# Writing two register-counted loops of a one-core transformer kernel out as straight programs

## Chip, cores and metric

One core of a Trainium2 chip runs the whole kernel. The metric is device time in microseconds (us), measured from the first to the last instruction with what lies around it; lower is better. The kernel before takes 4834.38 us, the median of three runs (4830.77 to 4835.53).

## The reference

The input is 32 batch elements of 512 tokens with 256 values, float32. The reference computes two feed-forward parts around an attention part:

```python
x = x + 0.5 * ffn(layernorm(x))
x = x + window_attention(layernorm(x))   # which adds its own input once more
x = x + 0.5 * ffn(layernorm(x))
```

`window_attention` has 16 heads of 16 values; a token sees the tokens at most 128 places away. `ffn` is a mixture of experts: every token goes through a shared SwiGLU (256 to 512 to 256) and through one of 32 routed SwiGLU experts of the same size, chosen by the largest router logit.

## The kernel before, in words

The kernel is written engine by engine. In each part every engine has its own program, and the engines meet only at semaphores: an instruction, or a bare wait before it, holds its engine until a counter has reached a value. What stands behind a waiting instruction on the same engine waits too. So the order of the work is the order in which each engine's program is written.

The parts follow each other with a barrier between them: `lead_ffn` (tiles named `f1r`), `shared_ffn` (`f1s`), `routed_ffn` (`f1e`), `attention` (`at`), and again `lead_ffn` (`f2r`), `shared_ffn` (`f2s`), `routed_ffn` (`f2e`) and a last `shared_ffn` (`f2t`). Matrix products at full precision are made of three products of rounded halves ("hi" and "lo").

**Attention** (line 1475) takes one batch element (512 tokens) at a time and works ahead: while batch b is finished, the projections of b+1 and the layer norm of b+2 are made. A batch is 16 steps, four groups of heads by four tiles of 128 queries. In a step:

- PE makes scores into `psS` (L2164), and then the same products turned, with each query's negated maximum added as two extra rows, into `psT` (L2179, L2182); it sums values into `psC` (L2194).
- DVE masks `psS` and takes the maxima (`maxima`, L2043) into `nmax`.
- PE turns the maxima (L2113), ACT and DVE split them into `mT_hi` (L1895) and `mT_lo` (L1992), and SP sends both by DMA into the extra rows of `q_st` (`maxima_in`, L1777). The first turned product of the next group waits for that transfer.
- ACT takes exponentials of `psT` into `probT` (L1921, L1924), and POOL cuts the window's edges (L1851, L1855).

The smaller products of a batch ("jobs": turning the normalised input L2122, projections L2103, turning the context L2117 and L2139, the output) are put at fixed steps by the table `SLOTS`. They share two PSUM banks, so a job waits until the job before it in its bank has been read. The second turn of the normalised input stands behind the split of the first maxima of the next batch (`mT_lo`), in the same bank.

Every engine's batches are run by `each_batch` (L1729): batches 0 and 1 written out, then a loop of 13 passes with two batches in each (batches 2 to 27; two, because buffers alternate), then batches 28 to 31 written out. In the loop the batch number is a register, so the values waited for and some places are computed in registers; in the written-out batches they are constants.

**The shared part** `shared_ffn` (line 649) takes a chunk of 512 tokens at a time through the three products of the SwiGLU (L1135, L1120) and the turning of the next chunk (L1107). `each_chunk` (L765) writes out the first 6 chunks (`ALONE`), loops over pairs, and writes out the last two. `f1s` has 24 chunks (16 of them in the loop), `f2s` and `f2t` 12 each (4 in the loop). PE always uses it; DVE uses it in `f1s` and `f2s`, ACT in `f2t`. The other engines have these chunks written out already. `lead_ffn` has no loop at this size, and the loops of `routed_ffn`, whose number of tiles depends on the data, are not touched.

Of the kernel before, what the change touches and what calls it, by code (L numbers as in the profile page):

```python
# [69 lines left out]
def positive(value):  # L70

    return not isinstance(value, int) or value > 0
# [576 lines left out]
def shared_ffn(nc, s, tag, x_d, xn_d, y_d, first, count, sw_hi, sw_lo, tokens, place, ident, ones_bf, scatter=None, gather=None):  # L649
# [4 lines left out]
    with ExitStack() as ctx:  # L654
# [10 lines left out]

        J, KD, D, KI, CH, E, NTL = s.J, s.KD, s.D, s.KI, s.CH, s.E, s.NTL
        PART = 16
        ALONE = 6
        GT = 8
        GROUPS = s.NTL // GT  # L670
        OTHERS = [c for c in range(s.NCH) if not first <= c < first + count]
# [92 lines left out]

        def each_chunk(eng, body):  # L765

            for c in range(ALONE):
                body(c, c % 2, c // 2)
            pairs = count // 2 - 1
            with eng.Fori(ALONE // 2, pairs) as i:  # L770
                for u in range(2):
                    body(2 * i + u, u, i)
            for c in range(2 * pairs, count):
                body(c, c % 2, c // 2)

        def is_last(c):
            return isinstance(c, int) and c == count - 1

        def rows_at(slot):

            def until(n):
                return min(s.NTL, (n * s.NTL + KI * SENDING - 1) // (KI * SENDING))

            return range(until(slot), until(slot + 1))
# [8 lines left out]
        def others_at(c):  # L793

            def until(n):
                return min(len(OTHERS), max(0, n - 1) * len(OTHERS) // (count - 1))

            return range(until(c), until(c + 1))

        with nc.Block() as block:  # L800
# [106 lines left out]
            @block.scalar  # L907
            def _(act):
                def hi_of(c, u):
                    act.wait_ge(t_ok, c + 1)  # L910
                    if positive(KI * c - KI):
                        act.wait_ge(gu_ps, KI * c - KI)
                    for k in range(KD):
                        last = act.copy(xT_hi[u][:, k, :], psT[k][:])  # L914
                    last.then_inc(hi_ok, 1)

                def scale_row(t):
                    u, i = t // GT % 2, t // GT // 2
                    if t % GT == 0:
                        act.wait_ge(source_in[u], 16 * i + 16)  # L920
                        if i:
                            act.wait_ge(sent[u], 16 * GT * i)
                    act.mul(scaled[u][:, t % GT, :], source[u][:, t % GT, :], score[:, t:t + 1]).then_inc(scaled_ok, 1)  # L923

                def slices(c, u, i):
                    for m in range(KI):
                        act.wait_ge(g_ps, KI * c + m + 1)
                        if positive(KI * c + m - 1):
                            act.wait_ge(h_ok, KI * c + m - 1)
                        act.activation(act_g[m % 2][:], psG[m % 2][:], ACT.Silu).then_inc(act_ok, 1)  # L930
                        act.wait_ge(h_ok, KI * c + m + 1)
                        if m == 0 and positive(J * c - J):
                            act.wait_ge(o_ps, J * c - J)
                        act.copy(h_hi[u][:, m, :], h[m % 2][:]).then_inc(hhi_ok, 1)  # L934
                        if m == 1 and not is_last(c):
                            hi_of(c + 1, 1 - u)
                        if scatter:
                            for t in rows_at(KI * c + m):
                                scale_row(t)

                if scatter:
                    act.activation(score[:], tokens.top_logit[:], ACT.Sigmoid).then_inc(score_ok, 1)
                    act.wait_ge(score_ok, 1)
                hi_of(0, 0)
                if scatter:
                    for c in range(count):
                        slices(c, c % 2, c // 2)
                else:
                    each_chunk(act, slices)

            @block.vector
            def _(dve):
                def lo_of(c, u):
                    dve.wait_ge(hi_ok, c + 1)
                    for k in range(KD):
                        last = dve.tensor_tensor(xT_lo[u][:, k, :], psT[k][:], xT_hi[u][:, k, :].bitcast(F32), ALU.subtract)  # L956
                    last.then_inc(lo_ok, 1)

                def add_own(c, u, i):

                    dve.wait_ge(x_in[u], 16 * i + 16)
                    dve.wait_ge(own_in[u], 16 * J * i + 16 * J)
                    dve.tensor_tensor(own[u][:], own[u][:], x[u][:], ALU.add).then_inc(own_ok, 1)

                def add_other(n):
                    u, i = n % RING, n // RING
                    dve.wait_ge(other_y_in[u], 16 * i + 16)
                    dve.wait_ge(other_in[u], 16 * J * i + 16 * J)
                    dve.tensor_tensor(other[u][:], other[u][:], other_y[u][:], ALU.add).then_inc(other_ok, 1)  # L969

                def add(c, j, u, i):

                    dve.wait_ge(o_ps, J * c + j + 1)
                    if j == 0:
                        if scatter:
                            dve.wait_ge(x_in[u], 16 * i + 16)
                        else:
                            dve.wait_ge(own_ok, c + 1)
                        if positive(i):
                            dve.wait_ge(y_out[u], 16 * i)  # L980
                    dve.scalar_tensor_tensor(y[u][:, j, :], psO[j % 2][:, 0:D], 0.5, (x if scatter else own)[u][:, j, :],  # L981
                                             ALU.mult, ALU.add).then_inc(y_ok, 1)
# [62 lines left out]
                def place_slot(c, m):  # L1045

                    if c < 2 and (c, m) != (0, 0):
                        places(KI * c + m)
                    elif (c, m) == (2, 0):
                        ranks_of_experts()  # L1050
                    elif (c, m) == (2, 2):
                        own_of_experts()
                    elif (c, m) == (3, 0):
                        flags_of_tiles()
                    elif (c, m) == (3, 2):
                        counts_of_quads()
                    elif (c, m) == (3, 3):
                        tables()

                def slices(c, u, i):  # L1060

                    for m in range(KI):
                        dve.wait_ge(act_ok, KI * c + m + 1)
                        dve.wait_ge(gu_ps, KI * c + m + 1)
                        if positive(KI * c + m - 1):
                            dve.wait_ge(hlo_ok, KI * c + m - 1)  # L1066
                        dve.tensor_tensor(h[m % 2][:], act_g[m % 2][:], psU[m % 2][:], ALU.mult).then_inc(h_ok, 1)  # L1067
                        dve.wait_ge(hhi_ok, KI * c + m + 1)
                        dve.tensor_tensor(h_lo[u][:, m, :], h[m % 2][:], h_hi[u][:, m, :].bitcast(F32),  # L1069
                                          ALU.subtract).then_inc(hlo_ok, 1)  # L1070
                        if m == 1 and not is_last(c):
                            lo_of(c + 1, 1 - u)
                        if positive(c):
                            for j in DOWN_AT.get(m, ()):
                                add(c - 1, j, 1 - u, i - 1 + u)
                        if m == 2 and gather:
                            for n in others_at(c):
                                add_other(n)
                        if m == 3 and gather:
                            add_own(c, u, i)  # L1080
                        if scatter and isinstance(c, int):
                            place_slot(c, m)

                if scatter:
                    first_places()
                    places(0)
                lo_of(0, 0)
                if scatter:
                    each_chunk(dve, slices)
                    dve.wait_ge(tables_ok, 4)  # L1090
                else:
                    for c in range(count):
                        slices(c, c % 2, c // 2)
                for j in range(J):
                    add(count - 1, j, (count - 1) % 2, (count - 1) // 2)

# [378 lines left out]
def attention(nc, s, y_d, routed_d, out_d, stack_d, w_inT, b_in, w_outT, b_out, place, ident):  # L1475
# [4 lines left out]
    with ExitStack() as ctx:  # L1480
# [11 lines left out]
        J, KD, D, B, T, H, HD = s.J, s.KD, s.D, s.B, s.T, s.H, s.HD  # L1492
# [235 lines left out]

        def each_batch(eng, body):  # L1729

            body(0, 0)
            body(1, 1)
            with eng.Fori(1, B // 2 - 2) as i:
                for v in range(2):
                    body(2 * i + v, v)
            for b in range(B - 4, B):
                body(b, b % 2)

        with nc.Block() as block:
# [628 lines left out]
```

## Time and profile before

| | |
|---|---|
| median of three runs | 4834.38 us |
| the profiled execution, its own time | 4834.61 us |
| its span, first to last instruction | 4833.1 us |
| PE busy | 4453.8 us (92%) |
| DVE busy | 2787.8 us (58%) |
| POOL busy | 2297.0 us (48%) |
| ACT busy | 2085.3 us (43%) |
| mean granted TensorE clock | 0.963 of full speed |

The profile shows one execution. Times run from the start of the span. PE is TensorE's matmuls and PEld its weight loads, which overlap; DVE is VectorE, ACT ScalarE, POOL GpSimd, SP the engine that issues most DMAs (its queue is SPq). "Idle before" is the time in which an engine did nothing before an instruction, with what ended it: another engine's work, a DMA, or "issue", where the engine waited for nothing that the profile shows. Register operations and branches are not counted as work. DMA queues of the kind "instruction" carry the program's own code to the engines. By the stages' own names, `f1r` and `f1s` end at about 725 us, `f1e` at about 1480 us, attention at about 3290 us, and the rest is the second feed-forward part.

### The profile page before, as it was taken

The numbers are of one execution on the slowest core, as the hardware profiler recorded it, in microseconds if no ns is written. First come the engines' busy times: TensorE is split into PE (matmuls) and PEld (weight loads), VectorE is DVE, ScalarE is ACT, GpSimd is POOL, SyncE is SP. The second block draws the span as 40 slices with busy tenths as digits, with TensorE's granted clock in tenths as the row PEclk, the third lists the DMA queues.
The fourth block names the chain that finished last, engine by engine and source line by source line (L and its number), as shares of the span: only waits on it lengthen the run. The fifth ranks groups of instructions, "written<-read, shape, count | busy, mean of one in ns | idle before, by whom it ended". The sixth has DMA issues, their size and how long they took to land. (4 is left out here: it accounts for less than half of the span.)

```text
span 4833.1 us, 101155 instructions
## 1 busy us (share of the span) xinstructions
PE 4453.8 (92%) x28094; PEld 3585.5 (74%) x28095; DVE 2787.8 (58%) x8521; ACT 2085.3 (43%) x4288; POOL 2297.0 (48%) x2451
## 2 busy tenths in 40 slices
PE   7889997999995999999999999997889799999998
PEld 6778886888884666666666666665778688888777
DVE  7864442333335777777777777876865333333355
ACT  3345432333332555555555555553335333333332
POOL 3444305455553555545554455543436535544355
PEclk9999999999997999999999999998989899999999
DMA  7766523343333545445554455543547533433277
GB/s 231 258 208 221 166 74 124 117 132 118 131 104 104 148 144 148 144 145 146 148 149 136 145 145 146 153 120 127 166 144 249 177 110 120 137 124 118 73 242 229
DMA packets 531016, 727.79 MB, mean 151 GB/s; under 512 B 43600, under 2 KB 390224, under 8 KB 530768
## 3 DMA queue, kind: packets, MB, share of 16 engines
q1 hardware_dynamic: 478544, 557.25, 37.7%
q0 software_dynamic: 52224, 167.82, 10.4%
q8 instruction: 85, 1.39, 0.1%
q14 instruction: 163, 1.34, 0.1%
HBM read 430.77 MB, written 292.03 MB: 150 GB/s over the span
## 5 line engine op out<-in xcount | busy, mean ns | idle before, releaser
L2043 DVE CUSTOM_DVE_ANT_0 at_masked<-at_psS,at_beyond 128x256 f32<-128x256 f32 (+1 forms) x2048 | 911.6, 484 | 345.1 <-PE at_psS L2164 301.2
L1924 ACT ACTIVATE at_probT<-at_psT 128x384 f32<-128x384 f32 x1024 | 455.2, 490 | 277.3 <-PE at_psT L2182 275.1
L1921 ACT ACTIVATE at_probT<-at_psT 128x512 f32<-128x512 f32 x512 | 305.9, 598 | 463.3 <-PE at_psT L2179 463.3
L2164 PE MATMUL at_psS<-at_k_st,at_q_st 96*128 96x256 f32 (+1 forms) x2048 | 487.3, 320 | 8.8 <-DMA at_q_st<-stack_d 5.3
L1851 POOL TENSOR_SCALAR_AFFINE_SELECT at_probT<-at_probT 128x512 f32<-128x512 f32 x384 | 246.3, 642 | 486.8 <-ACT at_probT L1924 386.9
L2164 PEld LDWEIGHTS at_psS<-at_k_st,at_q_st 96*128 96x128 f32 x2048 | 394.5, 197 | 47.1 <-DVE at_nmax L2043 14.2
L2182 PE MATMUL at_psT<-at_q_st,at_k_st 98*128 98x384 f32 x1024 | 394.0, 386 | 8.1 <-ACT at_probT L1924 7.3
L2194 PE MATMUL at_psC<-at_probT,at_v_col 128*32 128x256 f32 (+1 forms) x4096 | 389.8, 453 | 5.0 <-POOL at_probT L1855 1.4
L1855 POOL TENSOR_SCALAR_AFFINE_SELECT at_probT<-at_probT 128x512 f32<-128x512 f32 x384 | 244.4, 636 | 246.7 <-ACT at_probT L1921 246.7
L2182 PEld LDWEIGHTS at_psT<-at_q_st,at_k_st 98*128 98x128 f32 x1024 | 206.4, 202 | 83.5 <-ACT at_probT L1924 74.1
L2179 PE MATMUL at_psT<-at_q_st,at_k_st 98*128 98x512 f32 x512 | 247.7, 485 | 20.0 <-DMA at_q_st<-at_mT_lo 19.2
L1360 DVE TENSOR_TENSOR f2e_h<-f2e_act_g,f2e_psU 128x512 f32<-128x512 f32 x148 | 101.7, 687 | 250.3 <-PE f2e_psU L1408 250.3
L1364 DVE TENSOR_TENSOR f2e_hT_lo<-f2e_psH,f2e_hT_hi 128x512 fp32r<-128x512 f32 x148 | 102.3, 691 | 241.9 <-ACT f2e_hT_hi L1313 241.9
L2179 PEld LDWEIGHTS at_psT<-at_q_st,at_k_st 98*128 98x128 f32 x512 | 98.1, 192 | 192.5 <-ACT at_probT L1921 155.0
L1360 DVE TENSOR_TENSOR f1e_h<-f1e_act_g,f1e_psU 128x512 f32<-128x512 f32 x144 | 99.0, 687 | 244.0 <-PE f1e_psU L1408 244.0
L1364 DVE TENSOR_TENSOR f1e_hT_lo<-f1e_psH,f1e_hT_hi 128x512 fp32r<-128x512 f32 x144 | 99.6, 691 | 237.1 <-ACT f1e_hT_hi L1313 237.1
L1276 POOL TENSOR_SCALAR f2e_w_hi<-f2e_raw 128x3072 fp32r<-128x3072 f32 x32 | 88.9, 2777 | 290.7 <-PE f2e_psO L1428 286.7
L1276 POOL TENSOR_SCALAR f1e_w_hi<-f1e_raw 128x3072 fp32r<-128x3072 f32 x32 | 88.8, 2774 | 279.2 <-PE f1e_psO L1428 274.6
L1278 POOL TENSOR_TENSOR f1e_w_lo<-f1e_raw,f1e_w_hi 128x3072 fp32r<-128x3072 f32 x32 | 218.1, 6816 | 2.8
L1278 POOL TENSOR_TENSOR f2e_w_lo<-f2e_raw,f2e_w_hi 128x3072 fp32r<-128x3072 f32 x32 | 218.0, 6811 | 2.8
L867 POOL DMA_INDIRECT grouped_d<-f1s_scaled,place x128 | 128.3, 1002 | 130.3 <-ACT f1s_scaled L923 104.3
L1428 PE MATMUL f2e_psO<-f2e_w_hi,f2e_hT_hi 128*128 x592 | 179.0, 302 | 2.1 <-DVE f2e_hT_lo L1364 2.1
(424 smaller groups left out, 13838.2 us busy)
## 6 DMA issues: line engine op xcount, KB each, us to landing
stack_d<-at_pr_hi SPq DMA_DIRECT2D x128, 512.0 KB, 2.8
at_k_st<-stack_d SPq DMA_DIRECT2D x128, 384.0 KB, 4.2
at_q_st<-stack_d SPq DMA_DIRECT2D x256, 192.0 KB, 4.7
stack_d<-at_pr_lo SPq DMA_DIRECT2D x128, 256.0 KB, 3.1
grouped_d<-zeros SPq DMA_DIRECT2D x20, 1024.0 KB, 7.2
f2e_x<-grouped_d SPq DMA_DIRECT2D x148, 128.0 KB, 2.0
routed_d<-f2e_o SPq DMA_DIRECT2D x148, 128.0 KB, 1.7
f1e_x<-grouped_d SPq DMA_DIRECT2D x144, 128.0 KB, 2.0
```

Of the source, the lines that this page charges most:

```text
L1278: pool.tensor_tensor(w_lo[:, v * WN:(v + 1) * WN], raw[v][:], hi.bitcast(F32), ALU.subtract).then_inc(split_ok, 1)
L1360: dve.tensor_tensor(h[u % 2][:], act_g[u % 2][:], psU[:], ALU.mult).then_inc(h_ok, 1)
L1364: dve.tensor_tensor(hT_lo[u % 2][:], psH[:], hT_hi[u % 2][:].bitcast(F32), ALU.subtract).then_inc(hlo_ok, 1)
L1851: pool.affine_select(out=left, in_=left, compare_op=ALU.is_ge, fill=0.0, base=P - WINDOW, pattern=[[0, QUAD], [1, P]], channel_multiplier= ...
L1855: pool.affine_select(out=right, in_=right, compare_op=ALU.is_ge, fill=0.0, base=WINDOW - P, pattern=[[0, QUAD], [-1, P]], channel_multipli ...
L1921: act.activation(probT[t][:, 2 * i:2 * i + 2, 0:2 * P], bank[:].rearrange("p (h q) -> p h q", h=2), ACT.Exp).then_inc(ex_ok, 1)
L1924: act.activation(probT[t][:, i, :], bank[:, 0:3 * P], ACT.Exp).then_inc(ex_ok, 1)
L2043: last = dve.tensor_tensor_reduce(masked[(S_AT[t] + i) % S_BANKS][:, n * 2 * P:n * 2 * P + w].rearrange("p (a c) -> p a c", c=P), psS[(S_A ...
L2164: last = pe.matmul(psS[(S_AT[t] + i) % S_BANKS][:, n * 2 * P:n * 2 * P + w], q_st[g][0:ROWS, head, t * P:(t + 1) * P], k_st[g][0:ROWS, hea ...
L2179: pe.matmul(out[:].rearrange("p (h q) -> p h q", h=2), left, q_st[g][0:ROWS_MAX, 2 * i:2 * i + 2, qs], start=True, stop=True).then_inc(t_p ...
L2182: pe.matmul(out[:, 0:w], left, q_st[g][0:ROWS_MAX, i, qs], start=True, stop=True).then_inc(t_ps, 1)
L2194: last = pe.matmul(psC[i * VW:(i + 1) * VW, FIRST[t] * P:FIRST[t] * P + w], v_col[v][:, t, QUAD * g + i, :], probT[t][:, i, 0:w], start=(t ...
```

## The change

`each_batch` and `each_chunk` no longer emit a loop: they call the body once for every batch or chunk with a constant number. ACT in the first two shared parts and DVE in the last one had a written-out copy beside the looped one; they now use `each_chunk` too, which for them is the same program as before.

```diff
@@ shared_ffn
-        ALONE = 6
...
         def each_chunk(eng, body):
 
-            for c in range(ALONE):
-                body(c, c % 2, c // 2)
-            pairs = count // 2 - 1
-            with eng.Fori(ALONE // 2, pairs) as i:
-                for u in range(2):
-                    body(2 * i + u, u, i)
-            for c in range(2 * pairs, count):
+            for c in range(count):
                 body(c, c % 2, c // 2)
...
@@ shared_ffn, ACT
-                if scatter:
-                    for c in range(count):
-                        slices(c, c % 2, c // 2)
-                else:
-                    each_chunk(act, slices)
+                each_chunk(act, slices)
...
@@ shared_ffn, DVE
+                each_chunk(dve, slices)
                 if scatter:
-                    each_chunk(dve, slices)
                     dve.wait_ge(tables_ok, 4)
-                else:
-                    for c in range(count):
-                        slices(c, c % 2, c // 2)
...
@@ attention
         def each_batch(eng, body):
 
-            body(0, 0)
-            body(1, 1)
-            with eng.Fori(1, B // 2 - 2) as i:
-                for v in range(2):
-                    body(2 * i + v, v)
-            for b in range(B - 4, B):
+            for b in range(B):
                 body(b, b % 2)
```

No work is added, removed or put in another order; what changes is how it is encoded. DVE's program at the end of a pass of attention's loop (an odd batch) stood so before; the last row is the jump back to the pass's first instruction:

```order
L2036 REGISTER_ALU
L2043 ISA at_masked1,at_nmax1<-at_psS1,at_beyond 128x384
L2043 ISA at_nmax1 128x1
L2036 REGISTER_ALU
L2043 ISA at_masked2,at_nmax1<-at_psS2,at_beyond 128x384
L2043 ISA at_nmax1 128x1
L1983 TENSOR_SCALAR at_xn<-at_x,at_mv,at_rstd 128x256 x2
L1733 REGISTER_ALU
L1733 COMPARE_AND_BRANCH
```

In the changed kernel DVE's program at the same place, the end of an odd batch and the start of the next one (lines are 19 lower there), reads:

```order
L2024 ISA at_masked1,at_nmax1<-at_psS1,at_beyond 128x384
L2024 ISA at_nmax1 128x1
L2024 ISA at_masked2,at_nmax1<-at_psS2,at_beyond 128x384
L2024 ISA at_nmax1 128x1
L1964 TENSOR_SCALAR at_xn<-at_x,at_mv,at_rstd 128x256 x2
L2024 ISA at_masked0,at_nmax0<-at_psS0,at_beyond 128x256
L2024 ISA at_nmax0 128x1
L2024 ISA at_masked0,at_nmax0<-at_psS0,at_beyond 128x256
L2024 ISA at_nmax0 128x1
L1973 SCALAR_TENSOR_TENSOR at_mT_lo1<-at_psM0,at_mT_hi1 16x128
```

The register operations and the branch are gone, and the split of the first maxima (`mT_lo`) follows in a straight line. PE's program at the end of a pass stood so before:

```order
L2194 MATMUL at_psC<-at_probT2,at_v_col1 32x384 x4
L2179 MATMUL at_psT1<-at_q_st0,at_k_st0 128x512
L2161 REGISTER_ALU
L2164 MATMUL at_psS1<-at_k_st1,at_q_st1 128x384
L2161 REGISTER_ALU
L2164 MATMUL at_psS2<-at_k_st1,at_q_st1 128x384
L1733 REGISTER_ALU
L1733 COMPARE_AND_BRANCH
```

and reads now, at the end of an odd batch:

```order
L2175 MATMUL at_psC<-at_probT2,at_v_col1 32x384 x4
L2160 MATMUL at_psT1<-at_q_st0,at_k_st0 128x512
L2145 MATMUL at_psS1<-at_k_st1,at_q_st1 128x384
L2145 MATMUL at_psS2<-at_k_st1,at_q_st1 128x384
L2163 MATMUL at_psT0<-at_q_st0,at_k_st0 128x384
L2145 MATMUL at_psS0<-at_k_st2,at_q_st2 128x256 x2
L2163 MATMUL at_psT1<-at_q_st0,at_k_st0 128x384
L2175 MATMUL at_psC<-at_probT3,at_v_col1 32x256 x4
L2094 MATMUL at_psM0<-ident,at_nmax1 128x128
```

Here too the matmuls keep their order. The whole of PE's program grows from 8207 such rows to 14431, and DVE's from 3101 to 6940.

## Rows read from the trace of the kernel before

**Rows 1.** The page: busy time, and the granted clock in 40 slices.
```profile
PE 4453.8 (92%) x28094; PEld 3585.5 (74%) x28095; DVE 2787.8 (58%) x8521; ACT 2085.3 (43%) x4288; POOL 2297.0 (48%) x2451
...
PEclk9999999999997999999999999998989899999999
```

**Rows 2.** Busy time by stretch, attention's written-out batches: stretch, length, engines, clock, DMA.
```profile
core 0: us, PE busy (x) PEld busy (x) DVE busy (x) ACT busy (x) POOL busy (x), PEclk, DMA share, GB/s
1559.50:1611.90 52.40, 47.43 (x314) 31.43 (x313) 39.14 (x161) 29.38 (x63) 28.26 (x42) 0.97 0.50 142
1611.90:1664.60 52.70, 49.88 (x349) 34.19 (x348) 42.15 (x167) 30.12 (x65) 28.32 (x43) 1.00 0.52 152
...
3088.50:3141.30 52.80, 49.86 (x349) 34.19 (x348) 42.05 (x167) 30.21 (x65) 28.32 (x43) 1.00 0.53 151
3141.30:3194.00 52.70, 50.13 (x350) 34.21 (x349) 41.63 (x167) 30.30 (x65) 24.28 (x38) 1.00 0.48 142
```

**Rows 3.** Busy time by stretch, attention's loop: whole, first batch, one pass, its pieces.
```profile
1664.60:3088.50 1423.90, 1327.03 (x9050) 910.77 (x9049) 1096.95 (x4342) 779.36 (x1665) 739.75 (x1093) 0.97 0.50 145
...
1664.60:1720.30 55.70, 51.33 (x349) 34.82 (x348) 42.28 (x167) 29.77 (x65) 28.58 (x43) 0.97 0.50 144
1886.90:1996.30 109.40, 102.13 (x697) 70.27 (x696) 84.40 (x335) 60.12 (x129) 56.90 (x84) 0.97 0.50 146
1886.90:1890.30 3.40, 3.40 (x18) 2.50 (x18) 2.75 (x10) 2.55 (x6) 0.31 (x1) 0.50 0.47 156
1890.30:1992.70 102.40, 96.63 (x672) 65.99 (x670) 79.95 (x315) 57.08 (x122) 56.59 (x84) 1.00 0.51 150
```

**Rows 4.** Who waited for whom, 1664.6 to 3088.5: us in total, times, longest us.
```profile
PEld at_psC L2194 <- issue: 87.0, 375, 0.4
...
PE at_psM L2122 <- DVE at_mT_lo L1992: 39.7, 13, 3.7
DVE at_masked L2043 <- issue: 37.8, 12, 3.5
```

**Rows 5.** Timeline at the end of one pass, DVE, then PE: start us, us, instruction.
```profile
1880.98 0.73 DVE L1983 TENSOR_SCALAR at_xn<-at_x,at_mv,at_rstd 128x256 f32<-128x256 f32 x2
1884.65 0.42 DVE L2043 CUSTOM_DVE_ANT_0 at_masked<-at_psS,at_beyond 128x256 f32<-128x256 f32 x1 [2.94 <-issue]
...
1881.98 0.60 PE L2122 MATMUL at_psM<-ident,at_xn 128*128 128x128 f32 x4
1885.67 0.44 PE L2122 MATMUL at_psM<-ident,at_xn 128*128 128x128 f32 x2 [3.10 <-DVE at_mT_lo L1992]
```

**Rows 6.** DMA queues from 1773 to 3086 (loop), then 3088.5 to 3245.7 (written out).
```profile
q0 software_dynamic: 4595, 12.58, 3.8%
q14 instruction: 82, 0.67, 0.2%
...
q0 software_dynamic: 192, 0.52, 1.6%
q8 instruction: 9, 0.15, 0.4%
q14 instruction: 9, 0.07, 0.1%
```

**Rows 7.** Waits from 3088.5 to 3245.7, written-out batches: DVE's and PE's weight loads.
```profile
DVE at_masked L2043 <- PE at_psS L2164: 30.4, 33, 1.8
DVE at_pr_lo L2011 <- ACT at_pr_hi L1907: 2.0, 6, 0.3
...
PEld at_psC L2194 <- issue: 10.4, 45, 0.4
PEld at_psT L2179 <- DMA at_q_st<-at_mT_lo: 3.2, 3, 1.4
```

**Rows 8.** Busy time by stretch, shared chunks: f1s, f2s and f2t, written out and looped.
```profile
391.20:408.80 17.60, 17.60 (x106) 15.62 (x105) 8.23 (x14) 9.29 (x20) 8.66 (x10) 1.00 0.65 218
408.80:690.00 281.20, 281.20 (x1665) 249.26 (x1664) 131.60 (x224) 121.64 (x236) 74.80 (x77) 1.00 0.50 160
...
3707.30:3778.20 70.90, 70.90 (x417) 62.02 (x416) 32.55 (x56) 41.30 (x88) 47.73 (x48) 1.00 0.81 269
3778.20:3795.90 17.70, 17.70 (x106) 15.52 (x105) 8.13 (x14) 10.48 (x24) 9.45 (x10) 1.00 0.57 181
4687.10:4706.00 18.90, 17.88 (x106) 15.55 (x105) 11.41 (x18) 5.71 (x10) 13.16 (x13) 1.00 0.87 279
4706.00:4780.40 74.40, 71.18 (x418) 62.04 (x417) 44.28 (x68) 22.83 (x40) 47.49 (x45) 1.00 0.83 262
```

**Rows 9.** PE's timeline in the loop's first batch, and the DMA queues from 1706.5 to 1712.6.
```profile
1712.57 0.62 PE L2179 MATMUL at_psT<-at_q_st,at_k_st 98*128 98x512 f32 x1 [2.26 <-DMA at_q_st<-at_mT_lo]
...
q8 instruction: 1, 0.02, 1.3%
```

## The prediction

> **What bounds the kernel now.** I read the page first. PE is busy 92% of the span, and the clock line shows nearly full speed with one weaker slice near the middle [rows 1]. PE is the engine to follow, and a change that moves no work can only give back time in which PE stands still or runs at the lower of its two clock levels. So I looked for a place where the same work takes longer inside a loop than outside it. The busy time by stretch answers that directly, because both looped parts also have written-out copies of their bodies.
>
> In attention, a written-out batch takes 52.70, 52.80 and 52.70 us (batches 1, 28 and 29; 349 or 350 matmuls each), with PE busy 49.9 to 50.1 us and the clock at its full level, 2.4 GHz [rows 2]. DVE is busy 42 us there, ACT and POOL 30 or less. The loop runs batches 2 to 27 in 1423.9 us [rows 3]: 9050 matmuls, 26 times 348, so the same work, at 54.8 us a batch. One pass of two batches takes 109.4 us, against 105.5 for two written-out ones.
>
> Where the 3.9 us of a pass go is seen at its end. DVE finishes the last instruction of a batch at 1881.7, starts the next at 1884.65, and the 2.94 us between are put down to "issue": nothing that the profile shows held it [rows 5]. That is the jump back to the first instruction of the pass. Behind it PE waits 3.10 us, at the second turn of the normalised input, for `mT_lo`, which DVE makes right after the jump [rows 5]. Over the whole loop DVE has 12 such issue waits, 37.8 us together, and PE waits 39.7 us at that place, 13 times [rows 4]; 13 passes have 12 jumps back. Then the clock: the 3.4 us after that wait are granted at 0.50 (the lower level, 1.2 GHz) and PE gets through 18 matmuls in them, where 102.4 us at the full level carry 672, or 22 in 3.4 us [rows 3]. In the written-out stretch of 157.2 us DVE has no issue wait at its maxima among its waits at all [rows 7].
>
> **Why the jump costs.** The queues that carry code explain it. During the loop there is no packet on queue 8, but 82 of 8 KB on queue 14; in the written-out stretch queue 8 brings 9 packets of 16 KB, three a batch, and queue 14 brings 9 [rows 6]. I read queue 8 as PE's code and queue 14 as the other engines', since PE has by far the longest program. So PE keeps the whole pass in its store and jumps at no visible price, while some other engines fetch their pass anew each time. A fetch of code that comes next is hidden, one behind a jump is not.
>
> The Trainium skill, page "Runtime: NRT & Kernel Launch", section "Instruction fetch mechanics", says the same: code is fetched ahead in sequence, PE's store is larger than the others', and a taken branch to code that is not there stalls its engine. By that rule 12 stalls go and no new ones come; the trace agrees on DVE's 37.8 us, and on PE's missing packets.
>
> **The change part by part.**
>
> *Attention, batches 2 to 27.* At the mean written-out price, (52.70 + 52.80 + 52.70) / 3 = 52.73 us, 26 batches take 1371.1 us: 1423.9 - 1371.1 = 52.8 us less. I split this, because not all of it is the jump. Twelve jumps at 3.9 us are 47 us. The loop's first batch, which contains no jump back, takes 55.7 us, 3.0 over the price [rows 3]; there PE waited 2.26 us for the transfer of the maxima into `q_st`, in a stretch in which a 16 KB packet of code came by on queue 8 [rows 9]. Straight code brings such packets throughout, so I do not count this as removed. The gain I take is 52.8 - 3.0 = 49.8 us.
>
> *Register operations.* Waits on computed values are replaced by waits on constants, which takes hundreds of register operations out of the passes. They lie beside other work: PE's issue waits before the value sums are 87.0 us in 375 cases in the loop, 0.23 us each, and 10.4 us in 45 cases, also 0.23, written out [rows 4, 7]. I take 0. If they did cost something, it is already inside the difference of the two prices above.
>
> *The shared part.* In `f1s` 16 looped chunks take 281.2 us, 17.58 each, with PE busy throughout, and a written-out one 17.60. In `f2s` four looped ones take 70.9 us, 17.73 each, against 17.70; in `f2t` 74.4 us, 18.60 each, against 18.90 [rows 8]. The differences are -0.02, 0.03 and -0.30 us a chunk, or -0.3, 0.1 and -1.2 us for the 16, 4 and 4 chunks. The loops there cost nothing, because PE has its next chunk's work ready and no engine that jumps is late. I take 0, and -1.5 to 1 us as bounds.
>
> *New code to fetch.* PE now needs three packets a batch where it needed none; 26 batches need 78, six of which the loop's first pass fetched too, and the shared chunks add some: about 160 packets or a little more on queue 8 where the kernel before has 9 in three written-out batches [rows 6]. Their share of the DMA engines there is 0.4%. What covers them is that they come ahead of need: the three written-out prices include them already. If one delays a transfer of maxima as in [rows 9], PE loses up to the 3.0 us of that batch. If it never does, the price could be that of batch 0, 52.40 us, though that batch has fewer matmuls, 314 [rows 2]; I take it as the lower bound: 26 x 0.33 = 9 us more gain, besides the 3.0 us.
>
> *Sum.* The profiled execution's own time is 4834.6 us (the median of the runs is 4834.4). 4834.6 - 49.8 = 4784.8, so **4785 us**.
>
> **The rivals.**
>
> *Code packets collide again and again.* A batch has about 2.9 packets' worth of PE code, so the place in the batch at which packets arrive drifts, and they meet the transfer of the first maxima for some batches and miss it for others. In batches 28 to 30 PE's loads waited for it 3.2 us in all, longest 1.4 [rows 7]; those batches still took the normal price. For it: the 2.26 us of [rows 9]. If one batch in six loses 3.0 us, some four of 26, the gain falls from 52.8 to 40.8 us: 4794. One in three gives 4808.
>
> *The straight code is the slower one.* If every batch lost those 3.0 us, 26 x 3.0 = 78 us would stand against 52.8 gained: 4834.6 + 25.2 = 4860. It decides from 18 of 26 batches on (18 x 3.0 = 54). The mechanism would be that a 16 KB packet holds one of the DMA engines while a piece of the 8 KB maxima waits behind it, and PE waits for the last piece. Against it stand four written-out batches with packets at 52.4 to 52.8 us [rows 2].
>
> The Trainium skill, page "DMA: Bandwidth & Descriptors", states under "Arbitration" that a DMA engine takes turns between its queues a whole packet at a time, which speaks for these two rivals and against the change. By it alone every meeting would cost a packet's time; the trace shows meetings without a visible loss.
>
> *More than the jump returns.* If all batches run like the best ones and no packet collides, the time is 4834.6 - 52.8 - 9 = 4773.
>
> *The stall is not the jump's.* If DVE's 2.94 us came from something else that happens once in two batches, it would stay and the time with it, 4834. But batches 28 to 31 are two such pairs without it [rows 7].
>
> **How the numbers follow.** A measurement of this kernel tells about 0.2%, 9.7 us, from no change. The forecast, 4785 us (4779 to 4791 with the small terms above), has 0.68; repeated collisions, 4791 to 4808, 0.16; the better case, down to 4773, 0.09; no change 0.02; slower 0.05. The first three are all faster: 0.93. The range reaches from 4772 to 4806 and so leaves out the two last cases and the edge of the second.
>
> **What would show it.** In the changed profile a pair of batches in the middle of attention takes about 105.5 us, every batch alike. DVE's issue waits at its maxima, 37.8 us in this stretch, go to almost nothing, and so does PE's wait for `mT_lo`; the clock over attention reads 1.00 instead of 0.97. Queue 8 shows three packets a batch throughout. `f1s`, `f2s` and `f2t` keep their prices. I am wrong if batches between 2 and 27 take more than the written-out ones did: then PE's waits for the transfer of `mT_lo` should have grown, with the clock falling after them.

## The result, and the profile after

The changed kernel takes **4771.99 us** (median of four runs, 4768.34 to 4776.6), the kernel before 4832.58 beside it. The ratio is 0.9876 [0.9859, 0.9893]: 60.6 us faster by the medians, where 49.8 were forecast. The time forecast was 4785 us; 4771.99 lies at the very edge of the range, 4772 to 4806, a hundredth of a microsecond outside its rounded lower end. Measured once more it came to 4771.26 against 4828.07, a ratio of 0.9887 [0.9871, 0.9904], 56.8 us.

The page of the changed kernel: busy time, the clock line and the queues that carry code.

```profile
PE 4426.0 (93%) x28094; PEld 3568.1 (75%) x28095; DVE 2788.8 (58%) x8521; ACT 2091.7 (44%) x4288; POOL 2293.8 (48%) x2451
...
PEclk9999998999997999999999999998999899999999
...
q8 instruction: 168, 2.75, 0.2%
...
q14 instruction: 158, 1.29, 0.1%
```

The work is the same. PE is busy 27.8 us less than before [rows 1]: about that much of the gain is clock, since the same matmuls ran at the upper level more of the time. Queue 8 carries 168 packets for the whole program (about 160 were forecast).

Busy time by stretch of the changed kernel: batch 1, batches 2 to 27, then three single batches of them, and at last the chunks that were looped in `f1s`, `f2s` and `f2t` (us, busy time and instructions of each engine, PE clock, DMA share, GB/s).

```profile
1612.00:1664.20 52.20, 49.87 (x349) 34.23 (x348) 42.05 (x167) 30.19 (x65) 28.30 (x43) 1.00 0.53 153
1664.20:3038.70 1374.50, 1305.19 (x9053) 895.97 (x9052) 1096.32 (x4342) 787.00 (x1665) 737.12 (x1093) 0.99 0.53 151
...
1878.60:1930.30 51.70, 49.92 (x350) 34.25 (x349) 42.13 (x167) 30.24 (x65) 28.62 (x43) 1.00 0.52 155
1930.30:1982.60 52.30, 49.91 (x352) 34.23 (x351) 42.05 (x167) 30.26 (x65) 28.35 (x43) 1.00 0.52 153
1715.80:1771.60 55.80, 52.55 (x349) 36.41 (x349) 42.34 (x167) 30.49 (x65) 28.62 (x43) 0.94 0.50 144
...
408.70:689.90 281.20, 281.20 (x1665) 249.39 (x1664) 131.76 (x224) 121.65 (x236) 75.54 (x77) 1.00 0.50 161
3650.40:3721.50 71.10, 70.89 (x418) 62.05 (x417) 32.69 (x56) 41.39 (x89) 47.82 (x48) 1.00 0.81 268
4647.10:4721.40 74.30, 71.23 (x418) 62.12 (x417) 44.35 (x68) 22.82 (x40) 47.51 (x45) 1.00 0.83 262
```

Batches 2 to 27 fell from 1423.9 [rows 3] to 1374.5 us, 49.4 less: 52.87 a batch, where 52.73 were taken. The shared chunks kept their prices [rows 8]. But the batches are not alike: 51.7 and 52.3 us for two in a row, 55.8 for another, with a clock of 0.94.

The waits of DVE, and then of PE, in the same stretch (us in total, times, longest), and the packets of code in it.

```profile
DVE at_masked L2024 <- PE at_psS L2145: 237.0, 264, 2.1
```

```profile
PE at_psT L2160 <- DMA at_q_st<-at_mT_lo: 23.5, 21, 1.9
...
PE at_psM L2103 <- DVE at_mT_lo L1973: 0.2, 1, 0.2
```

```profile
q8 instruction: 73, 1.20, 0.4%
q14 instruction: 85, 0.70, 0.2%
```

DVE's issue waits at its maxima (37.8 us) and PE's wait for `mT_lo` (39.7, now 0.2) are gone [rows 4]. What grew is PE's wait for the transfer of the first maxima. In the kernel before, PE's waits in batches 2 to 27 hold this row:

```profile
PE at_psT L2179 <- DMA at_q_st<-at_mT_lo: 11.2, 22, 2.3
```

It went from 11.2 to 23.5 us. In the batch of 55.8 us the timeline has one such wait of 1.55 us, and the stretches before and behind it show what follows.

```profile
1762.72 0.50 PE L2160 MATMUL at_psT<-at_q_st,at_k_st 98*128 98x512 f32 x1 [1.55 <-DMA at_q_st<-at_mT_lo]
```

```profile
1757.30:1764.10 6.80, 5.25 (x40) 3.28 (x37) 5.08 (x23) 2.12 (x4) 5.65 (x7) 1.00 1.05 255
1764.10:1770.90 6.80, 6.80 (x33) 5.13 (x29) 4.64 (x21) 3.30 (x7) 1.40 (x3) 0.50 0.17 48
```

A wait of 1.55 us was followed by 6.8 us at the lower level, 1.2 GHz, in which PE was busy throughout with 33 matmuls. No packet of code is on the queues while this transfer runs (1756.8 to 1762.7), so it was not PE's code that made this wait long.

### The profile page after: what moved, and what is told of

It reads as the page before. It is cut to its first block and busy times, and to the rows that moved or that the text cites. A ratio compares the mean times of both kernels' runs of the same rounds, so it can differ in the third digit from the quotient of the medians.

```text
span 4775.1 us, 94055 instructions
## 1 busy us (share of the span) xinstructions
PE 4426.0 (93%) x28094; PEld 3568.1 (75%) x28095; DVE 2788.8 (58%) x8521; ACT 2091.7 (44%) x4288; POOL 2293.8 (48%) x2451
```

## The experiments

The theory: DVE's jump back is the whole cost of the old loop; the jumps of PE, ACT, POOL and SP are free. The rivals: other engines' jumps cost too; register operations cost; the shared part gives something; PE's packets of code take a part back. Most kernels use an `each_batch` that can be looped for one engine alone:

```diff
-        def each_batch(eng, body):
+        def each_batch(eng, body, looped=False):
-            for b in range(B):
-                body(b, b % 2)
+            if not looped:
+                for b in range(B):
+                    body(b, b % 2)
+                return
+            body(0, 0)
+            body(1, 1)
+            with eng.Fori(1, B // 2 - 2) as i:
+                for v in range(2):
+                    body(2 * i + v, v)
+            for b in range(B - 4, B):
+                body(b, b % 2)
```

**Attention alone.** The kernel before, with `each_batch` written out and `each_chunk` as it was.

> Only attention's loop is written out; the shared parts keep theirs. If the whole gain is attention's (my forecast took 0 for the shared parts), the time is that of the changed kernel, about 4772 us within 5. If the shared loops carried the part of the gain that I had not forecast (60 us measured against 50), it is 4777 to 4782.

4774.18 us, ratio 0.9892 [0.9876, 0.9909]: the changed kernel's time. The shared part's share is nothing that this measurement can tell.

**DVE alone looped.** The changed kernel with `each_batch(dve, body, looped=True)`.

> All engines are written out but DVE, which keeps attention's loop. If DVE's jump alone made the stall, it is back whole: 12 waits of about 3 us at the end of a pass, and 4815 to 4835 us. If it took the other engines' jumps too, at least half of the loss stays away: under 4800 us.

4819.86 us, ratio 0.9987 [0.9977, 0.9996]: 46 us slower than attention alone written out beside it, so most of the gain is gone. DVE's stall and PE's wait for `mT_lo` are back in every pass, but not whole: 12 of DVE's 25 issue waits are 1.9 to 2.5 us long (the others 0.2 or less), where the kernel before has 12 of 2.9 to 3.5.

```profile
DVE at_masked L2033 <- issue: 26.5, 25, 2.5
PE at_psM L2112 <- DVE at_mT_lo L1982: 26.0, 13, 2.6
```

The shorter stall comes with fewer packets of code. At each of the twelve stalls of the kernel before, two packets of 8 KB on queue 14 start as DVE stops (within 0.7 us of it); here it is one. One stall of [rows 5] (1881.4 to 1884.7), then one here (1877.7 to 1880.2):

```profile
q14 instruction: 2, 0.02, 2.3%
...
q14 instruction: 1, 0.01, 1.3%
```

The written-out shared part lies ahead of attention on DVE too and so moves DVE's loop in its code. That this saves the packet is likely: with every engine looped in attention, queue 14 brings 94 packets in batches 2 to 27 in the kernel before and 82 where the shared part alone is written out (below), about one a pass less.

**PE alone looped,** the reverse for PE: `each_batch(pe, bodies, looped=True)` in the changed kernel.

> All engines are written out but PE, which keeps attention's loop. If packets of PE's code delay the transfer of the maxima in the changed kernel (PE's waits for it there 23.5 us in batches 2 to 27, against 11.2 before), they go: no packets on queue 8 in the loop, PE's wait back to about 11 us or less, every batch at 51.7 to 52.3 us, 4750 to 4765 us in all. If PE's own jump or its register operations cost, or the packets do not matter, it is 4772 us or more.

A miss: 4849.9 us, ratio 1.0044 [1.0027, 1.0061], slower than the kernel before, in which PE is looped as well. The next one missed in the same way.

**DVE alone written out:** `looped=True` for SP, POOL, ACT and PE in the changed kernel.

> Attention's batches are written out on DVE alone; PE, ACT, POOL and SP keep the loop, and the shared parts are written out. If DVE's jump alone made the stall, PE's wait for the split maxima goes as in the changed kernel: 4765 to 4790 us. If every engine's jump stalls and the next one takes DVE's place, most of the loss stays: over 4805 us, with ACT, POOL or SP standing still once every two batches.

4860.22 us, ratio 1.0063 [1.0047, 1.008]. In both, PE itself now stands still at the end of each pass; the waits of PE and the queues in batches 2 to 27, here of the second:

```profile
PE at_psT L2172 <- issue: 41.6, 12, 4.0
```

```profile
q8 instruction: 114, 1.87, 0.5%
q14 instruction: 50, 0.41, 0.1%
```

PE fetches its pass anew every time, 114 packets where the kernel before has 6. The loop is the same; what differs is where it lies in PE's code, since the shared parts ahead of it were written out.

Counted in the built programs, a pass of PE's loop is 1626 instructions, and a packet holds 256 (26 batches of 768 instructions took 78 packets in a run below: 26 x 768 / 78 = 256). Counted from the program's start, the pass begins 17 instructions behind a packet's border in the kernel before, and so lies in seven packets (17 + 1626 = 1643, seven hold 1792). In these two it begins 183 behind one and reaches into an eighth (1809). The theory now was: seven stay in PE's store (the part of its program that it holds), eight do not.

Three kernels tested it, beside the shared part alone.

**Place kept, PE looped.** The kernel before's shared loops; in attention PE looped and the others written out.

> As the kernel in which PE alone keeps attention's loop, but the shared parts keep their loops too, so that PE's loop lies where it lay before. If the place decides, PE fetches nothing in the loop, the maxima's transfer meets no packet, and every batch takes 51.7 to 52.5 us: 4750 to 4770 us in all, a little under the changed kernel. If a looped PE beside written-out engines is slow in itself, it is again about 4850 us.

4761.01 us, ratio 0.9861 [0.9845, 0.9877], as expected. Batches 2 to 27 have six packets on queue 8 and no issue wait of PE at the jump:

```profile
1663.90:3021.80 1357.90, 1299.97 (x9049) 891.28 (x9048) 1095.54 (x4342) 786.45 (x1665) 737.00 (x1093) 1.00 0.53 152
...
q8 instruction: 6, 0.10, 0.0%
```

**Place kept, DVE alone written out.** The kernel before, with attention's loop left on PE, ACT, POOL and SP.

> DVE alone is written out in attention, all other loops are kept, the shared ones too, so PE's loop lies where it lay. If DVE's jump alone makes the stall, 4765 to 4790 us. If another engine's jump (ACT, POOL or SP) takes its place, more than 4800 us, and that engine has issue waits once a pass.

4770.52 us, ratio 0.9878 [0.9859, 0.9896]: writing out DVE's loop alone brings the changed kernel's time. Busy time in batches 2 to 27, 63.6 us less than before, and the packets of code there:

```profile
1665.80:3026.10 1360.30, 1298.63 (x9049) 890.33 (x9048) 1092.49 (x4342) 775.42 (x1665) 737.46 (x1093) 1.00 0.52 152
...
q14 instruction: 51, 0.42, 0.1%
q8 instruction: 6, 0.10, 0.0%
```

The packets say which engines fetch anew. Counted in the built program, DVE written out is about 224 instructions a batch; a packet of 8 KB, half of PE's, holds 128, so 26 batches take 26 x 224 / 128 = 45.5 of the 51 packets. Some six are left for ACT, POOL and SP: their passes are not fetched anew. Their loops are not free to the last: POOL stands still once, for 3.9 us, and PE waits 2.0 us behind it. The kernel with PE looped in its kept place, measured beside this one, is 9.5 us faster, 2.4 of it in batches 2 to 27 by the profiles. The two ratios' intervals overlap, and what the loops of ACT, POOL and SP have to do with the rest was not tested.

**Place shifted, nothing else.** The kernel before with 167 more instructions in PE's program ahead of attention's batches, waits on attention's loaded inputs (two waits make one instruction, and the block's end adds two):

```diff
+            @block.tensor
+            def _(pe):
+                for _ in range(330):
+                    pe.wait_ge(in_, 16 * 8)
```

> The kernel before with its loops, and 167 more instructions on PE (waits on a counter already reached, and the ends of their block) ahead of attention, in the setup where PE is idle; they move PE's loop in its code by less than one packet of 256. If the place decides, queue 8 brings packets in every pass, PE stands still over 3 us behind each jump, and the time is 20 to 60 us over the kernel before. If not, it is the kernel before within 8 us.

4861.62 us, ratio 1.0072 [1.0055, 1.0089]: 34 us slower, though no instruction of the loop was touched. Not all of it is the loop. By the profiles batches 2 to 27 take 25.2 us more than the 1423.9 of [rows 3], and attention's first matmul starts 7.8 us later behind the last one of `f1e`: the added waits hold up the setup. The stretch, and that matmul in the kernel before and in this one:

```profile
1670.90:3120.00 1449.10, 1342.59 (x9049) 913.76 (x9048) 1098.54 (x4342) 779.32 (x1665) 739.10 (x1093) 0.96 0.49 144
...
1512.18 1.12 PE L2122 MATMUL at_psM<-ident,at_xn 128*128 128x128 f32 x4 [33.33 <-DVE at_xn L1983]
...
1522.24 1.11 PE L2127 MATMUL at_psM<-ident,at_xn 128*128 128x128 f32 x4 [41.13 <-DVE at_xn L1988]
```

Two neighbouring matmuls of one step on PE's timeline, at the end of a pass:

```profile
1994.81 0.52 PE L2169 MATMUL at_psS<-at_k_st,at_q_st 96*128 96x384 f32 x2
1998.40 0.68 PE L2187 MATMUL at_psT<-at_q_st,at_k_st 98*128 98x384 f32 x1 [3.08 <-issue]
```

Over batches 2 to 27 PE has these, and 114 packets on queue 8:

```profile
PE at_psT L2187 <- issue: 43.1, 13, 4.0
```

DVE, which still loops here, has no issue wait left at its maxima: its stall falls into PE's.

**The shared part alone.** The changed kernel with the old `each_batch` for every engine.

> The shared parts are written out, attention keeps its loop. My forecast's view (loops of the shared parts cost nothing, and nothing else hangs on them) gives the time of the kernel before, within 5 us. The view that the two kernels with a looped PE were slow because their longer shared parts shift PE's loop to another place in the code gives a slower kernel, by 20 to 60 us: PE fetches its pass anew in each pass, eight packets on queue 8, and stands still over 3 us behind each jump.

4858.67 us, ratio 1.0063 [1.0047, 1.008]. Half of this change, made alone, costs 31 us, though `f1s`, `f2s` and `f2t` take what they took within 2.5 us: it moves PE's loop in attention to a place where every pass is fetched anew.

```profile
1659.80:3118.90 1459.10, 1341.15 (x9049) 912.92 (x9048) 1099.77 (x4342) 779.19 (x1665) 738.95 (x1093) 0.97 0.50 143
```

```profile
PE at_psT L2168 <- issue: 43.8, 13, 4.1
```

**Where the packets come.** That PE looped ran at 4761.0 and PE written out at 4772.0 pointed at PE's own packets. In the changed kernel a batch is 726 instructions of PE, 2.84 packets, so the borders drift through the batch. By the DMA records of its first profile, a packet of PE's code runs during the transfer of the first maxima in 11 of the 26 batches. PE waits 11.4 us for the transfer in these eleven. In the other fifteen it waits 12.1 us, about what it waits in all 26 where hardly any code of PE comes by (10.9 in the kernel with PE looped in its kept place). In eight of the eleven it waits 1.2 us or more, and in all but one of these a border lies, by the count, up to 35, or 240 to 255, instructions ahead of the product that waits: two batches in every six. To fix the place, a pair of twin kernels makes each batch 768 instructions, three whole packets, by 42 more instructions in PE's projections: 84 waits on a count that PE has just waited for.

```diff
+                        for _ in range(24 if n == 3 else 20):
+                            pe.wait_ge(xlo_ok, KD * b + KD)
```

In the first a border lies 23 instructions ahead of the waiting product in every batch. The second has 130 more instructions of PE ahead of attention (256 waits, as in the shifted kernel), which put it 153 ahead.

> The changed kernel with 42 more instructions on PE in each batch (waits on a counter already reached, behind the four projections), so that a batch is 768 instructions, three packets, and the packet border lies at the same place in every batch: 23 instructions ahead of the first turned product, where in the changed kernel the slow batches have it (27, 31, 35, 249, 253). If packets of code that meet the maxima's transfer cost the slow batches their time, nearly every batch is now slow: 53 to 55 us a batch, 4800 to 4850 us in all, with the transfer landing 5.5 us or more after its issue. If the slow batches have another cause, it differs from its twin by less than 10 us.

> The same 42 instructions in each batch, and 130 more in the setup, so that the border lies 153 instructions ahead of the first turned product, where the changed kernel's batches are quick. If the packets are the cause, no batch is slow: 51.8 us and up to 1.2 us for the added instructions, 4748 to 4780 us in all, 40 to 75 us under its twin. If not, the twins agree within 10 us.

They take 4787.19, ratio 0.9919 [0.9902, 0.9935], and 4757.92, ratio 0.9859 [0.9842, 0.9875]: 29.3 us apart. The direction is as expected and the size smaller (40 to 75 for the twin's difference; the first was to be at 4800 or more). Busy time in batches 2 to 27 and PE's wait for the transfer, of the first:

```profile
1657.40:3045.10 1387.70, 1305.39 (x9049) 895.45 (x9048) 1096.20 (x4342) 787.04 (x1665) 737.12 (x1093) 0.99 0.52 150
```

```profile
PE at_psT L2162 <- DMA at_q_st<-at_mT_lo: 37.1, 26, 2.3
```

and of the second:

```profile
1664.90:3018.20 1353.30, 1297.45 (x9049) 889.38 (x9048) 1095.51 (x4342) 786.39 (x1665) 737.22 (x1093) 1.00 0.52 154
```

```profile
PE at_psT L2167 <- DMA at_q_st<-at_mT_lo: 9.7, 14, 1.4
```

The same 78 packets came in both. In the first a packet of PE's code runs during the transfer in each of the 26 batches, in the second in none. A meeting costs (1387.7 - 1353.3) / 26 = 1.3 us on the mean: 1.05 of it PE's wait ((37.1 - 9.7) / 26), the rest mostly clock, as PE's busy time shows (7.9 us less, 0.3 a batch). The 42 added waits a batch cost nothing visible; the second twin is the fastest kernel of this study.

**Two again.** In the same job as the twins, the changed kernel and the one with PE looped in its kept place.

> The changed kernel once more, beside the others on one chip. My forecast's terms (attention's batches 2 to 27, 49 us) are the whole gain if its ratio is that of the kernel with attention alone written out, 0.989 to 0.990; if written-out code gains elsewhere too, the ratio is that of the first measurement or less, 0.987.

> PE alone looped in attention, in the place where its pass stays in its store, once more beside the changed kernel: by the packets that it does not fetch, 10 to 20 us faster than the changed kernel; if the first result was chance, within 5 us of it.

4771.26 us, ratio 0.9887 [0.9871, 0.9904], and 4763.51, ratio 0.987 [0.9853, 0.9886]; 7.8 us apart, where 10 to 20 were expected, or under 5 if the first result was chance. The changed kernel's ratio lies between the two values named and decides neither way. The changed kernel's second profile has batches 2 to 27 at:

```profile
1661.70:3029.20 1367.50, 1299.30 (x9052) 889.93 (x9052) 1096.50 (x4342) 787.13 (x1665) 738.96 (x1093) 1.00 0.52 152
```

That is 7.0 us less than in its first profile, so one kernel's profiles differ by this much in the stretch.

## Why the prediction was right, and where it was off

**The bound and the jump: right.** The gain lies where the end of a pass was read. DVE's jump is the cause: without it the kernel reaches 4770.5 (DVE alone written out), with it alone 4819.9, though the stall is then 2 us a pass and not 3, with one packet to fetch in place of two. What DVE waits for at the jump is code: in all twelve stalls of the kernel before, the packets of queue 14 that start as DVE stops are the only ones that start on any queue until it goes on. The 3 us stall of DVE, the wait of PE behind it and the lower clock after that are one event; the clock's part is seen in PE's busy time over batches 2 to 27, 1327.0 us in the old loop and 1298.6 with DVE alone written out.

**Other engines' jumps: right in the main.** ACT, POOL and SP jumped in the kernel with DVE alone written out, and its time is the changed kernel's. The prediction let "some other engines" fetch their pass anew; by the packets of queue 14 it is DVE alone. That the three jumps cost nothing is shown only to within the 9.5 us named there.

**PE's jump at no price: right for the kernel before, but not a property of the loop.** The prediction read zero packets on queue 8 as "PE keeps the whole pass in its store". That holds by the place of the loop: 167 instructions ahead of it turn it into 3.0 to 4.0 us a pass. Two places were tried, 17 and 183 or 184 behind a border; where between them it turns was not measured. The Trainium skill, page "Runtime: NRT & Kernel Launch", section "Instruction fetch mechanics", gives PE a store of 128 KiB, eight blocks of 16 KiB. By that size alone a pass that touches eight blocks would still fit (an estimate from the page's figure); the runs show one on seven kept and one on eight fetched anew.

**The shared part at 0: right within this change only,** because attention has no loop left that it could shift. Made alone it is a loss of 31 us.

**The price of a written-out batch: two errors that cancelled.** This is the step that was off in its working. 52.73 us was taken as the plain price, with 3.0 us besides for one meeting of packet and transfer. In fact each of the three batches behind the mean holds such a meeting already: a packet of queue 8 runs during its transfer, and PE waits for it. The waits in the three stretches of [rows 2]:

```profile
PE at_psT L2179 <- DMA at_q_st<-at_mT_lo: 1.1, 1, 1.1
...
PE at_psT L2179 <- DMA at_q_st<-at_mT_lo: 1.2, 1, 1.2
...
PE at_psT L2179 <- DMA at_q_st<-at_mT_lo: 0.7, 1, 0.7
```

A batch in which PE does not wait for it takes 51.7 us in the changed kernel. At that price 26 batches would take 26 x 51.7 = 1344 us; the second twin, clear of the meetings, comes to 1353.3, and the changed kernel to 1374.5, 21 us more: 13.8 in PE's waits for the transfer (23.5 against 9.7) and 7.7 in PE's busy time, the clock. The reserve of 3.0 us was small, but the price had the rest of it inside. That 49.8 us were forecast for this stretch and 49.4 came is luck: in the changed kernel's second profile it is 56.4.

**The rivals.** Repeated collisions are real: PE's wait for the transfer doubled. The prediction saw "meetings without a visible loss", because the loss was in its reference. The clock falls four times in batches 2 to 27, for 20.4 us in all, but two of the four falls come after a wait without a packet, the one of 1.55 us shown above among them. Their price is 1.3 us each on the mean, not the 3.0 taken from [rows 9]. At 1.3 us, a meeting in every batch costs 34 us, not 78, and the straight code stays faster, as the first twin shows (4787). "Every batch alike" was wrong: a mean of 52.87, with single ones from 51.7 to 55.8.

**Turns between queues.** The twins show meetings that cost PE 1.05 us of waiting each. The Trainium skill, page "DMA: Bandwidth & Descriptors", section "Arbitration", lets a DMA engine finish a whole packet of one queue before it turns to the next; the twins agree with that rule's direction. Which DMA engine and which packet make a transfer late was not looked into.

**The rest of the sum stays open.** By profiled executions the gain is 58.0 us (4834.6 to 4776.6), of which 49.4 lie in batches 2 to 27. The other 8.6 are spread: attention's start is 1.9 us shorter, its end from batch 28 on 4.6, and the other stages differ by up to 2.5 us in either direction. The runs of the kernel before lie between 4820 and 4836 us over all jobs, and the profiled one, on which the sum was built, is at the slow end. Batches 28 to 31, written out in every kernel here, take 198 to 206 us in their profiles, 205.7 in the kernel before. That these 8.6 us are such scatter is likely and not shown. The forecast was therefore made against an execution a few microseconds too long, and the kernel after is a few faster than its stretch explains.

**A better version** came out of the test of the packets: written out, with three whole packets a batch and the border clear of the transfer, 4757.92 us, 13 under the changed kernel measured beside it.

## What to carry to other kernels

Idle time put to "issue" at the end of a loop's pass, on an engine that another waits for, is a price to be read off against a written-out copy of the same body. That a loop is free on one engine may be owed to the place of its code: after any edit ahead of it, look at the packets of code in its stretch again. When a loop is written out, its code becomes traffic; if a short transfer sits on the critical path, make the code of one iteration a multiple of a packet and move the border away from it.

## What was not expected of the hardware

- A loop that nobody edited lost 25 us when 167 instructions were put ahead of it: seven packets for a pass stayed in PE's store, eight did not.
- When PE does miss, it pays 2.8 to 4.1 us a pass, about as much as DVE's miss (2.9 to 3.5 in the kernel before), and then the lower clock: 1342.6 us busy in batches 2 to 27 against 1327.0 before.
- Packets of code, 0.4% of the DMA engines' time, moved the whole kernel by 29 us through their place alone.
